# Layer-0 attention: the query and key normalisation and the output scaling move from GpSimd to VectorE

**Trace summary.** One profiled execution on the slowest core, in us unless ns is written; L12 is line 12 of the kernel. 1 busy time (PEld: TensorE's weight loads), 2 busy tenths in 40 slices (PEclk: granted clock), 3 DMA queues, 4 the chain that ended last, 5 costly groups with the idle time before them and its releaser, 6 DMA issues. The chain is left out here.

```text
span 2063.1 us, 36065 instructions
## 1 busy us (share of the span) xinstructions
PE 1621.8 (79%) x13931; PEld 821.1 (40%) x13931; DVE 1165.9 (57%) x2098; ACT 884.6 (43%) x1438; POOL 827.5 (40%) x475
## 2 busy tenths in 40 slices
PE   1368459879899898989989984528992788888888
PEld 1146325435354444545444432315651233333233
DVE  6223366685656666565664722641462678788771
ACT  0111215536455554645554551023220465666556
POOL 1500544555857668585767784350005300000000
PEclk9689758989999999999999997659995688889888
DMA  4113210000000000000000001032211000000000
GB/s 154 53 34 106 47 21 12 11 7 22 7 23 12 13 17 14 22 7 23 12 13 13 13 15 57 21 112 86 82 57 50 3 2 17 2 17 2 2 7 16
DMA packets 57110, 62.01 MB, mean 30 GB/s; under 512 B 12890, under 2 KB 42862, under 8 KB 56046
## 3 DMA queue, kind: packets, MB, share of 16 engines
q1 hardware_dynamic: 52846, 51.32, 7.9%
q0 software_dynamic: 4096, 8.40, 1.5%
HBM read 40.34 MB, written 18.48 MB: 29 GB/s over the span
## 5 line engine op out<-in xcount | busy, mean ns | idle before, releaser
L1488 POOL TENSOR_TENSOR a_prob_sum<-a_prob_sum,a_prob 128x1024 f32<-128x1024 f32 (+2 forms) x224 | 486.3, 2171 | 173.5 <-ACT a_prob L1436 154.4
L1436 ACT ACTIVATE a_prob<-a_st,a_table 128x512 f32<-128x512 f32 (+3 forms) x640 | 351.7, 625 | 344.7 <-PE a_st L920 178.9
L1553 DVE TENSOR_REDUCE a_maxima<-a_ring 128x16 f32<-128x512 f32 (+3 forms) x640 | 353.3, 600 | 160.5 <-PE a_ring L1246 115.0
L1943 DVE TENSOR_REDUCE a_maxima<-a_mx 128x1 f32<-128x512 f32 (+3 forms) x640 | 352.5, 604 | 153.6 <-PE a_mx L1927 58.9
L2183 ACT ACTIVATE a_prob<-a_st 128x1024 f32<-128x1024 f32 (+3 forms) x320 | 269.1, 894 | 212.8 <-PE a_st L2101 97.5
L1341 PE MATMUL a_ot<-a_prob,a_values 128*64 128x512 f32 (+3 forms) x1280 | 279.3, 554 | 0.0
L1927 PE MATMUL a_mx<-a_ks,a_qs 32*128 32x512 f16 (+3 forms) x640 | 188.7, 394 | 73.5 <-DVE a_maxima L1943 70.5
L1246 PE MATMUL a_ring<-a_k_hi,a_q_hi 64*128 64x512 f16 (+3 forms) x640 | 159.0, 369 | 78.4 <-DVE a_maxima L1553 40.0
L2117 PE MATMUL a_ot<-a_prob,values_all 128*32 128x512 f32 (+3 forms) x1280 | 176.2, 627 | 0.2 <-ACT a_sums L2175 0.2
L1927 PEld LDWEIGHTS a_mx<-a_ks,a_qs 32*128 32x128 f16 x640 | 46.4, 93 | 278.1 <-DVE a_maxima L1943 208.4
L1314 PE MATMUL a_st<-a_q_hi,a_k_hi 64*128 64x512 f16 (+4 forms) x704 | 133.4, 342 | 0.0
(11 more groups left out here) (257 smaller groups left out, 2618.7 us busy)
## 6 DMA issues: line engine op xcount, KB each, us to landing
a_rden<-rden_wide SPq DMA_DIRECT2D x64, 128.0 KB, 2.9
f_w<-in_w SPq DMA_DIRECT2D x28, 256.0 KB, 2.9
expert_in<-zeros SPq DMA_DIRECT2D x5, 1024.0 KB, 10.5
f_rows<-expert_in SPq DMA_DIRECT2D x16, 256.0 KB, 3.1
expert_out<-f_result SPq DMA_DIRECT2D x16, 256.0 KB, 2.2
shared_w<-in_w SPq DMA_DIRECT2D x12, 256.0 KB, 2.9
a_table<-in_head_table SPq DMA_DIRECT2D x16, 140.5 KB, 2.2
parts<-p_part_t SPq DMA_DIRECT2D x4, 512.0 KB
```

The source lines that it names most:

```text
L1436: e = act.activation(prob[:, s % NPROB, a, c0:QW], ps_st[s % 2][:, a, c0:QW], ACT.Exp, bias=table[x][:, a, at:at + 1])
L1488: pool.tensor_tensor(into[:, :, c0:QW], into[:, :, c0:QW], here[:, :, c0:QW], ALU.add).then_inc(added, 2 if r == TPQ - 2 else 1)
L1553: dve.reduce_max(maxima[:, qt // TPQ, a, qt % TPQ, at:at + count], bank[:, 0:hi - lo].rearrange("p (w k) -> p w k", k=WINDOW), AX_X).then_ ...
L1943: dve.reduce_max(own.maxima[:, qt // TPQ, a, qt % TPQ, n:n + 1], bank[:, 0:hi - lo], AX_X).then_inc(done, 1)
```

**Old kernel.**

- median of 3 runs: 2065.94 us (2064.87 to 2070.64)
- the profiled execution, its own time: 2064.87 us
- its span in the trace: 2063.1 us
- TensorE busy in the span: 1621.8 us (79%)
- VectorE busy: 1165.9 us (57%)
- ScalarE busy: 884.6 us (43%)
- GpSimd busy: 827.5 us (40%)

**Reference program.**

```python
q, k, v = heads(xn @ w_q), *heads(xn @ w_kv)      # 16 heads of 64
k, v = concat([null_k, k]), concat([null_v, v])
q = q / norm(q) * q_scale;  k = k / norm(k) * k_scale
sim = 8 * q @ k.T + distance * slope[head]         # causal mask
out = softmax(sim) @ v
return out.transpose(0, 2, 1, 3).reshape(b, n, -1) @ w_out
```

**Patch.** GpSimd keeps only the running sums. The four normalisations of a steady pair go to VectorE, one in each of four slots in a row (slots 25 to 28). For them the preparation of the next pair begins in slot 11 instead of 9, and the value projection in slot 4 instead of 2. `scale_out` goes to VectorE, in the same slot and behind the same waits. Two waits that are no longer needed for order between the engines fall away.

```diff
-NEXT0 = Ahead0(9)
-POOL_NORM0 = {ENDS0[2]: (0, 1), ENDS0[3]: (2, 3)}
+NEXT0 = Ahead0(11)
-V_AT0 = {2 + u: u for u in range(V_UNITS0)}
+V_AT0 = {4 + u: u for u in range(V_UNITS0)}
...
         @block.gpsimd
-            def normalise(pair, g):
...
-                pool.wait_ge(newton_step, pair * NEWTON_STEPS + NEWTON_STEPS)
-                pool.tensor_tensor(rows, rows, r.unsqueeze(3).to_broadcast([P, TPQ, 4, DH0]), ALU.mult).then_inc(qn_done, 1)
-            def scale_out(qb, count):
...
-                pool.tensor_tensor(out_t[:, :], out_raw[qb % 2][:, :], rden[:, :], ALU.mult).then_inc(scaled, 1)
             def step(i, first=False, last=False):
...
+                for n in range(2 * NS0):
+                    add(i, n, n // NS0, n % NS0, first, last)
...
         @block.vector
...
                     dve.wait_ge(ss_done, pair * NQB + NQB)
-                    if not (isinstance(pair, int) and pair == 0):
-                        dve.wait_ge(qn_done, pair * NQB)
...
             def invert(count):
-                if is_past(count):
-                    dve.wait_ge(scaled, count)
                 dve.wait_ge(den_turned, 32 * count + 32)
                 dve.reciprocal(rden_rows[:, :], den_rows[:, :]).then_inc(inverted, 1)
+            def scale_out(qb, count):
+                dve.wait_ge(rden_loaded, 32 * count + 32)
+                dve.wait_ge(ot_read, count + 1)
+                dve.tensor_tensor(out_t[:, :], out_raw[qb % 2][:, :], rden[:, :], ALU.mult).then_inc(scaled, 1)
...
                         invert(i * (2 * NQB) + outs_before(x, INVERT_AT0[s]))
+                    if s in SCALE_AT0 and is_born(x, SCALE_AT0[s], first):
+                        scale_out(SCALE_AT0[s], i * (2 * NQB) + outs_before(x, SCALE_AT0[s]))
...
-                        if at is not NEXT0 and s in at.norm:
+                        if s in at.norm:
                             normalise(2 * i + pair, at.norm[s])
```

More of the change, by code:

```diff
@@ L1489, in add @@
                                        ALU.add).then_inc(added, 2 if r == TPQ - 2 else 1)
-            def normalise(pair, g):
-                rows = raw[:, TPQ * g:TPQ * g + TPQ, :].rearrange("p t (g d) -> p t g d", d=DH0)
-                r = rnorm[:, 4 * TPQ * g:4 * TPQ * (g + 1)].rearrange("p (t g) -> p t g", g=4)
-                pool.wait_ge(newton_step, pair * NEWTON_STEPS + NEWTON_STEPS)
-                pool.tensor_tensor(rows, rows, r.unsqueeze(3).to_broadcast([P, TPQ, 4, DH0]), ALU.mult).then_inc(qn_done, 1)
-            def scale_out(qb, count):
-                pool.wait_ge(rden_loaded, 32 * count + 32)
-                pool.wait_ge(ot_read, count + 1)
-                pool.tensor_tensor(out_t[:, :], out_raw[qb % 2][:, :], rden[:, :], ALU.mult).then_inc(scaled, 1)
-            def step(i, first=False, last=False):
[L1504 to L1512, removed]
+            def step(i, first=False, last=False):
+                for n in range(2 * NS0):
+                    add(i, n, n // NS0, n % NS0, first, last)
             link = chain(pool, zeroed)
```

**Outcome.** Change in run time: +0.92%.

The changed kernel takes 2080.55 us (median of 20 runs, 2068.26 to 2088.02), the one before, run beside it, 2060.47 us (20 runs, 2049.55 to 2075.97). The ratio is 1.0092, 95% interval 1.0070 to 1.0112: 0.92% slower, or 19 us (the two medians differ by 20 us).

The account below looks back on a forecast made before the run. The prediction took TensorE to bound the layer-0 attention, often waiting for VectorE's in-order work. It added 12 us of delay and took off 4 us gained, +8 us on 2065.9: 2074 us, range 2054 to 2098.

Parts of the forecast that it names:

- What bounds the stretch: In the layer-0 attention TensorE sets the pace, 117 to 118 us busy of every 130; GpSimd is no limit.
- The size of the multiply: In the layer-0 attention each of 32 output multiplies takes 0.9 us on VectorE, half of a normalisation.
- The share that reaches TensorE: Of the 64 us of work added to VectorE, a sixth to a quarter delays TensorE: 12 us.
- The burst of normalisations: Four normalisations in four slots in a row on VectorE, 7 us, soon hold up the next maximum matmuls.
- The gain: Of TensorE's wait for the output multiply on GpSimd, at most 8.5 us, half is gained: 4 us.
- The sum: For the whole kernel, +12 - 4 = +8 us on 2065.9; slower by over 0.3% had chance 0.56.

**Why the prediction was right in direction and wrong in its sizes.**

The main cause of the 0.92% loss is the output multiply on VectorE, held up by GpSimd's running additions. In a steady pair (one turn of the pipeline over two heads, 40 slots, 119.5 us before and 122.1 changed) it takes 2.8 us in slot 29 instead of 0.69. It stands in VectorE's list ahead of the maxima that free the ring of PSUM banks, so TensorE waits 3.31 us there. With an operation of the same size that reads one SBUF operand in its place, the changed kernel took 0.9970 of the time before (0.9932 to 1.0008) instead of 1.0092, and a steady pair 118.0 us. With the multiply put back on GpSimd, the kernel took 0.9989 (0.9958 to 1.0020). With the multiply alone moved, it took 1.0081 (1.0051 to 1.0111). The normalisations are the second cost, 15 us against the multiply's 21, and the new schedule gave 17 us back.

- *What bounds the stretch.* The prediction said TensorE, with VectorE's in-order list as the thing it waits for, and room on GpSimd. That held. TensorE's waits behind the maxima, from 460 to 1240 us, rose from 19.5 to 52.3 us; with the multiply back on GpSimd they were 31.2, with the new schedule alone 25.3. The 8.5 us behind GpSimd's output multiply went away.
- *The size of the multiply.* This is the term that was mis-sized most. It was priced at 0.9 us, half of a normalisation. Its mean is 1.42 us, and the mean hides two kinds: 0.69 us in the 20 places where no GpSimd addition was running when it began, and 2.0 to 2.9 us in the 12 where one was. The prediction had a sign of it before it: on VectorE the twelve old normalisations took from 1.2 to 3.4 us for the same shape. Here that spread was a wait inside the instruction, which a median doesn't price.
- *The share that reaches TensorE.* The prediction took a sixth to a quarter of 64 us, 12 us, for all the moved work alike. In fact the moved work cost 36 us (15 and 21), and the multiply's part comes in one slot of a steady pair and is nearly all or nothing. With only the multiply moved, slot 29 held two delays, 2.33 us of waiting for the DMA and 1.7 us of hold-up (2.38 - 0.69), and the pair grew by 3.7 us. With the DMA wait taken away the pair was back at 119.5 to 120.7 us, and with the hold-up taken away at 119.3 to 120.0. In the changed kernel slot 29 has no DMA wait; that the normalisations take its place is read from the timeline.
- *The burst of normalisations.* The prediction put weight on the four in a row. With them and the new schedule, but without the multiply, the pair took 119.3 us against 117.3 with the schedule alone: they cost 2.0 us a pair and 15 us in all (0.9989 against 0.9917). Spread over slots 25 to 36 they cost more, not less (pairs of 122.0 to 125.2 us, 1.0144 for the whole kernel), as more of them met a GpSimd addition. With one-input sums in their place the changed kernel fell from 1.0092 to 1.0050 and its pair from 122.1 to 120.1 us; with a one-input operation in the multiply's place it fell to 0.9970 and 118.0.
- *What was not counted.* The new schedule gained 2.2 us a pair (0.9917 of the time before, 0.9878 to 0.9955, by itself). The prediction gave it no term, though TensorE's 15.0 us behind the null columns stood in its own rows and went away with it. A step of the inverse square roots, itself held up by a GpSimd addition (2.2 us for 128x64 elements), stands ahead of the null columns' copy before and behind it after. That this caused the wait is read from the order of the timeline and wasn't tested by itself.
- *The gain.* Half of the 8.5 us behind GpSimd's output multiply, 4 us, was counted as gained. With the multiply's place on VectorE taken by the one-input operation and nothing else moved, the kernel was 12 us faster than before (0.9943, 0.9911 to 0.9975); it leaves the division out, so 12 us is about what such a move could give without the hold-up and the second input.
- *The sum.* +8 us was forecast, 19 us measured. In steps from one kernel to the next it is -17 us for the schedule, +15 for the normalisations on top of it and +21 for the multiply on top of both; for a steady pair -2.2, +2.0 and +2.8. The last pair, with no normalisations beside it, took 97.7 us before, 97.6 with the multiply on GpSimd and 105.0 changed. That the forecast came as near as 11 us is partly luck: the moved work cost three times the 12 us that it was priced at, and a gain that had no term took half of that back.

The Trainium skill, page "SBUF — State Buffer", section "SBUF: two separate sides", says that VectorE and GpSimd share one pair of ports under an exclusive lock, taken by a VectorE operation in a two-port mode, or by one with two SBUF inputs against a GpSimd operation that reads SBUF, and held for the whole instruction. The traces agree: with two inputs the multiply took 2.0 to 2.9 us beside the additions and ended about 0.55 us after the one that was running when it began; a reduction with one input took 0.67 to 0.69 us in all 32 places, in the same slots behind the same waits; and GpSimd's additions slow down as well (four in 12.12 us instead of 9.85). Priced by that rule, the multiply would be its own 0.69 us plus up to a whole 128x1024 addition, 2.4 us in the mean before, an estimate of 3.1 us at most; the longest of the 32 took 2.89. One SBUF input is not always enough to be spared: the step of the inverse square roots above has only one and took 2.2 us beside an addition. Whether it ran in a two-port mode no trace here shows.

Open: why the changed kernel with the one-input operation gained 4.1 us a pair, when its hold-up in slot 29 was 2.1 us. Another 1.6 us lies in the first normalisation, which in the three pairs compared took 2.8 to 2.9 us in the changed kernel and 1.2 in this one; why it is spared there isn't shown. The multiply on the new schedule with the normalisations left on GpSimd wasn't run. If the parts added up, it would take about what the kernel before took, so the multiply is the larger of two costs and not the only one. A later place of the multiply in the list wasn't tried.

**What to carry to other kernels.**

Before moving a two-input SBUF operation from GpSimd to VectorE, look at what GpSimd does in the slot where it will land: add up to a whole GpSimd instruction to its price where those run back to back, and nothing where they don't. A wide spread of durations for one shape in the trace before is the warning. Price a delay slot by slot against that slot's slack, since two delays that are each absorbed can cost nearly their full length together (here 2.3 and 1.7 us cost 3.7); and when a change carries a re-schedule with it, cost that as a part of its own.

**What the runs showed of the hardware that was not expected.**

- A VectorE multiply of 128x512 f32 with both inputs in SBUF took 0.69 us or 2.0 to 2.9 us, the profile showing the hold-up as the instruction's own busy time; a maximum over the same elements, with one SBUF input, took 0.67 to 0.69 us everywhere.
- The hold-up goes both ways: GpSimd's 168 additions of 128x1024 onto the running sum had a mean of 2390 ns before and 2475 ns changed.
- Very small operations suffer too, one with a single SBUF input among them: a scaling of 128x64 f32 elements took 2.21 to 2.22 us in five pairs of the kernel before, each time beside a GpSimd addition, and 0.20 us in the one place where GpSimd was idle.
